# Cross-attention on one Trainium2 core: the last keys scored apart, and the value products of three rounds done together

## The chip, the cores and the metric

The kernel runs on one core of one Trainium2 chip. The metric is the device time of one execution in microseconds (us), the median of several. TensorE is called PE below, VectorE DVE, ScalarE ACT, GpSimd POOL, and the queue that issues the large transfers SP.

## The reference, cut to what matters

A decoder layer on 32 sequences of 56 rows and 256 features: self-attention, cross-attention to a context of 1500 rows, and a feed-forward part with routed low-rank experts. Each is added to its input and normalized. The change is in the cross-attention, which takes the context as keys and as values, without weights:

```python
qh = q.reshape(B, Sq, 16, 16).transpose(0, 2, 1, 3)      # 16 heads of 16, Sq = 56
kh = k.reshape(B, Sk, 16, 16).transpose(0, 2, 1, 3)      # Sk = 1500, v is the same array
scores = jnp.einsum('bhqd,bhkd->bhqk', qh, kh) / math.sqrt(16)
causal = ki <= qi + (Sk - Sq)                            # only the last 55 keys are ever masked
scores = jnp.where(causal, scores, -10000.0)
out = jnp.einsum('bhqk,bhkd->bhqd', jax.nn.softmax(scores), vh)
```

All of it is in float32.

## The kernel before

**Rounds.** `cross_attention` does one sequence (a "batch") after the other, 12 rounds for each (`HR`), numbered h = 0 to 11. The 8 pairs of heads lie in two halves `k` of 4 pairs, 32 partitions for a pair, and two pairs (`PG`) share a round: `half_round(h)` gives the half k, the pair of pairs rr, and the third of the keys g, 0 to 2. So three rounds in a row, g = 0, 1, 2, are one *group*: the same four heads against keys 0 to 499, 500 to 999 and 1000 to 1499. A batch has 4 groups, the kernel 128. The loop body covers two batches (`par` 0 and 1); it is a loop for DVE, ACT, POOL and SP, and written out for PE.

**One round.** PE works in this order:

- `maxima_scores(h, 0)` and `(h, 1)`: scores with the queries on the partitions, 500 columns, for the maxima of softmax. They run 9 rounds ahead of the rest (`job`), so on the other two row groups of the array than the keys of the round. Each result is a *unit* in one of three PSUM banks (4 to 6, `RING1`), and DVE takes its maximum (`maximum`: one reduction, and in g = 2 two more short instructions for the last 55 keys). `bank_free` lets PE write a unit only when the unit three before has been reduced.
- `keys(h)`: the scores again, now with the keys on the partitions, 4 tiles of 125 keys for each of the two pairs, 112 columns each. Pair j writes bank 2 (h mod 2) + j.
- `values`: the products of the exponentials with `cX` (values and ones) of earlier rounds, 16 short matmuls for a round on all 128 rows of the array and 32 columns each. They go into bank 7 (`O`), of which they use columns 0 to 223. Round g = 0 does those of round h - 3, g = 1 none, g = 2 those of h - 4 and h - 3.
- `shift(h)`: one matmul for each pair that adds the negative maximum to all four tiles. Its end releases `exponentials(h)` on ACT, one instruction over both banks, into one of four buffers `pT`.

In g = 2 the last tile holds the keys that can be masked. There `shift` waits for DVE's `mask`, which waits for `keys(h)` (semaphore `s_st`) and overwrites 61 partitions of tile 3. DVE does it ahead of `maximum(h, 0)`.

Twice in a batch, at h = 4 and h = 10 (`MU`), PE turns the maxima of a half (`turn_max`, a transpose ahead of the round's scores, into a bank of the ring). It waits for DVE's `largest` (done at h = 3 and h = 9) and POOL's `split`, and ACT's `place_max` copies the result to `mT`. Once in a loop body, at h = 6 of par 0, `finish` transposes the attended rows into a bank of the ring, and DVE's `inverse`, `divide`, `residual` and so on come between its maxima. ACT's `evacuate` takes bank 7 at h = 2.

The scores and values of float32 have two records for each matmul in the trace; `shift` works on rounded float32 (F32R) and has one.

Of the kernel before, what the change touches and what calls it, by code (L numbers as in the profile page):

```python
# [29 lines left out]
KT = 125  # L30
# [5 lines left out]
RG = 4  # L36
# [441 lines left out]
MU = (4, HR - 2)  # L478
# [38 lines left out]
def cross_attention(nc, a):  # L517

    with ExitStack() as ctx:
# [16 lines left out]
        pT = sb("probsT", [KT, 4, 2, RG * PR])  # L536
# [5 lines left out]
        sel = sb("sel32", [P, KT], F32R)  # L542
        fill = sb("fill", [P, 1])
# [15 lines left out]
        s_st, s_tm, s_ma, s_ex = sem("last_keys_scored"), sem("last_keys_masked"), sem("shifted"), sem("exp_ready")  # L559
        s_pv, s_aT, s_at = sem("attended"), sem("aT_ready"), sem("attended_turned")  # L560
        s_rd, s_y0, s_y, s_bn, s_ag = sem("rden2_ready"), sem("y0_ready"), sem("y2_ready"), sem("bn2"), sem("ag2")
        s_va, s_pw, s_x2 = sem("va2_ready"), sem("rstd2_ready"), sem("x2_ready")
        UB, O = 4, 7

        with nc.Block() as block:
# [89 lines left out]
            def _(pe):  # L655
                def bank_free(i, unit, first=False, begun=0):

                    n = UNITS.index(unit)
                    m, back = n - RING1, 0
                    if first and m >= 0 and UNITS[m][2] == "f":  # L660
                        m -= RING1
                    if m < 0:
                        m, back = max(p for p in range(len(UNITS)) if p % RING1 == n % RING1), 1
                    if back == 0 and m < begun:
                        return UB + n % RING1
                    par, h, kind = UNITS[m]
                    if kind == "m":
                        pe.wait_ge(s_mT, (i - back) * 4 + par * 2 + MU.index(h) + 2)
                    elif kind == "f":
# [21 lines left out]
                def turn_max(i, par, h, first=False, begun=0):  # L691

                    bank = bank_free(i, (par, h, "m"), first, begun)
                    pe.wait_ge(s_lo, i * 4 + par * 2 + MU.index(h) + 2)
                    nc.tensor.transpose(ps[:, bank, 0:PR], nh[:].bitcast(F32), cst[0:PR, 0:PR]).then_inc(s_mp, 1)
# [9 lines left out]
                def keys(i, par, h):  # L705

                    k, rr, g = half_round(h)
                    if not (isinstance(i, int) and i == 0 and par == 0 and h < 2):

                        pe.wait_ge(s_ex, i * 2 * HR + par * HR + h - 1)  # L710
                    for t in range(4):
                        for j in range(PG):
                            rows = slice(32 * (PG * rr + j), 32 * (PG * rr + j) + 32)
                            at = (g * 4 + t) * KT
                            last = nc.tensor.matmul(  # L715
                                ps[0:KT, 2 * (h % 2) + j, t * PR:(t + 1) * PR], cT[rows, par, k, at:at + KT],
                                qbd[rows, par, k, :, :].rearrange("p h n -> p (h n)"), start=(t == 0), stop=False,
                                skip_group_check=True)
                            if g == NU - 1 and t == 3:
                                last.then_inc(s_st, 1)  # L720

                def shift(i, par, h):

                    k, rr, g = half_round(h)
                    if g == 0 and rr == 0:
                        pe.wait_ge(s_mT, i * 4 + par * 2 + k + 1)
                    if g == NU - 1:
                        pe.wait_ge(s_tm, i * 8 + par * 4 + h // NU + 1)
                    for j in range(PG):
                        rows = slice(32 * (PG * rr + j), 32 * (PG * rr + j) + 32)  # L730
                        nc.tensor.matmul(ps[0:KT, 2 * (h % 2) + j, 0:RG * PR], sel[rows, :],  # L731
                                         mT[rows, k:k + 1, :].to_broadcast([32, RG, PR]), start=False, stop=True,
                                         skip_group_check=True).then_inc(s_ma, 1)

                def values(i, par, h):

                    k, rr, g = half_round(h)
                    pe.wait_ge(s_ex, i * 2 * HR + par * HR + h + 1)
                    if h < NU:
                        pe.wait_ge(s_cx, (i * 2 + par) * 2 * PIECES + (g + 1) * 2 * PIECES // NU)  # L740
                    if h == 0 and not (isinstance(i, int) and i == 0 and par == 0):
                        pe.wait_ge(s_aT, i * 2 + par)
                    for t in range(4):
                        for c in range(RG):
                            w = cX[:, par, g * 4 + t, 2 * (RG * k + PG * rr) + c, :]
                            last = nc.tensor.matmul(  # L746
                                ps[32 * c:32 * c + 32, O, (2 * k + rr) * T:(2 * k + rr + 1) * T], w,
                                pT[:, h % 4, c // 2, t * PR + c % 2 * T:t * PR + (c % 2 + 1) * T],
                                start=(g == 0 and t == 0), stop=(g == NU - 1 and t == 3), skip_group_check=True)
                    last.then_inc(s_pv, 1)  # L750

                def body(i, first, last_body):
                    for par in range(2):
                        for h in range(HR):
                            if h in MU and not (last_body and par == 1 and h == MU[1]):
                                turn_max(i, par, h, first)
# [5 lines left out]
                            if par == 0 and h == 0:  # L762
                                if first:
                                    pe.wait_ge(s_sel, 2)
# [8 lines left out]
                pe.wait_ge(s_one, 3)  # L773
                begun = UNITS.index((1, LEAD, 0))
                for h in range(LEAD, HR):
                    if h == MU[1]:
                        turn_max(-1, 1, h, begun=begun)
# [13 lines left out]
            def _(dve):  # L791
# [25 lines left out]
                def mask(i, par, h):  # L817
# [3 lines left out]
                    bank = 2 * (h % 2)  # L821
                    o = ps[64:KT, bank:bank + 2, 3 * PR:4 * PR]
# [27 lines left out]
                def aggregate(i):  # L850
                    dve.wait_ge(s_sel, 3)
# [13 lines left out]
                nc.vector.tensor_copy(sel[:], C("sel").to_broadcast([P, KT])).then_inc(s_sel, 1)  # L865
                nc.vector.tensor_copy(mx[:, :, NU + 1], C("row_start", PR).to_broadcast([PR, NP])).then_inc(s_sel, 1)
                dve.wait_ge(s_sel, 3)
# [34 lines left out]
            def _(act):  # L902
                def exponentials(i, par, h):
                    act.wait_ge(s_ma, i * 4 * HR + par * 2 * HR + 2 * h + 2)
                    if not (isinstance(i, int) and i == 0 and par == 0 and h < 4):

                        act.wait_ge(s_pv, i * 2 * HR + par * HR + h - 3)
                    bank = 2 * (h % 2)
                    nc.scalar.activation(pT[:, h % 4, :, :], ps[0:KT, bank:bank + 2, 0:RG * PR],  # L909
                                         ACT.Exp).then_inc(s_ex, 1)  # L910

                def place_max(i, par, h):
# [3 lines left out]
                    bank = UB + UNITS.index((par, h, "m")) % RING1  # L916
# [4 lines left out]
                    nc.scalar.activation(mT[:, k, :], ps[:, bank, 0:PR], ACT.Copy).then_inc(s_mT, 1)  # L921
# [9 lines left out]
                def body(i, first, last_body):  # L931
                    for par in range(2):
                        for h in range(HR):
                            if h in MU and not (last_body and par == 1 and h == MU[1]):
# [3 lines left out]
                            exponentials(i, par, h)  # L938
# [626 lines left out]
```

## Time and profile before

| | |
|---|---|
| median of 3 runs | 1415.24 us (1413.89 to 1420.2) |
| the profiled execution | 1425.01 us, of which span 1423.2 us |
| cross-attention, first to last shift | 237.8 to 1116.7 us |
| PE busy over the span | 1291.4 us (91%) |
| DVE busy | 811.5 us (57%) |
| ACT busy | 487.7 us (34%) |

Times in rows are us from the span's start unless marked ns. A busy PE is a PE with a matmul in flight; ends of matmuls are modelled, so what can be read from them is when they start. In the stretch that the change touches, the distance from one shift to the next is the clock of the kernel.

### The profile page before, as it was taken

What the parts mean: (1) busy time and instruction counts of PE and PEld (TensorE: products, weight loads), DVE (VectorE), ACT (ScalarE), POOL (GpSimd) and SP (SyncE); (2) the same over time, 40 slices, a digit from 0 to 9 for tenths busy, and PEclk for the clock granted to TensorE, in tenths of its full rate; (3) what the DMA queues carried; (4) which work ended last, traced back from release to release, by engine and by line L of the source; (5) the groups of instructions that cost most, each with busy time, mean ns of one, the idle gap of its engine ahead of it and who ended that gap; (6) DMA issues with size and microseconds to landing.
All of it is one profiled execution on the core that took longest, in us unless ns stands there. A gap on an engine that the chain in (4) does not pass through costs nothing. (4 is left out here: it accounts for less than half of the span.)

```text
span 1423.2 us, 53389 instructions
## 1 busy us (share of the span) xinstructions
PE 1291.4 (91%) x23132; PEld 898.1 (63%) x23132; DVE 811.5 (57%) x2118; ACT 487.7 (34%) x716; POOL 396.2 (28%) x838
## 2 busy tenths in 40 slices
PE   5576749999999999999999999999998799999997
PEld 2344435777777777777777777777777644545443
DVE  1577745666666666666667666676665212232323
ACT  2133321444444444444444444444443322121210
POOL 0645432211311222221231222113111044343433
PEclk9777775999999999999999999999998899999999
DMA  7300001334343343343344334344344000000000
GB/s 222 101 0 0 0 0 42 98 105 122 113 120 112 113 129 93 125 125 101 116 120 119 103 123 121 96 129 120 105 140 84 2 1 0 1 14 1 13 0 27
DMA packets 72124, 112.41 MB, mean 79 GB/s; under 512 B 8828, under 2 KB 62332, under 8 KB 71932
## 3 DMA queue, kind: packets, MB, share of 16 engines
q1 hardware_dynamic: 71932, 109.39, 25.9%
q8 instruction: 176, 2.88, 0.9%
q14 instruction: 16, 0.13, 0.0%
HBM read 107.55 MB, written 1.84 MB: 77 GB/s over the span
## 5 line engine op out<-in xcount | busy, mean ns | idle before, releaser
L803 DVE TENSOR_REDUCE mx<-ps 112x1 f32<-112x500 f32 (+1 forms) x768 | 489.4, 652 | 202.6 <-PE ps L686 200.9
L686 PE MATMUL ps<-ctxT,qbd 32*112 32x500 f32 x1536 | 581.7, 635 | 20.4 <-POOL ctx_ones L645 8.3
L909 ACT ACTIVATE probsT<-ps 125x896 f32<-125x896 f32 x384 | 352.2, 917 | 470.5 <-PE ps L731 465.0
L715 PE MATMUL ps<-qbd,ctxT 32*125 32x112 f32 x6144 | 435.9, 281 | 0.5 <-issue 0.5
L715 PEld LDWEIGHTS ps<-qbd,ctxT 32*125 32x125 f32 x6144 | 377.1, 187 | 3.0 <-issue 1.4
L686 PEld LDWEIGHTS ps<-ctxT,qbd 32*112 32x112 f32 x1536 | 185.6, 175 | 159.6 <-DVE mx L803 85.1
L746 PE MATMUL ps<-probsT,ctx_ones 125*32 125x56 f32 x12288 | 207.4, 216 | 3.1 <-issue 2.9
L746 PEld LDWEIGHTS ps<-probsT,ctx_ones 125*32 125x32 f32 x12288 | 168.6, 111 | 31.9 <-issue 4.4
L731 PE MATMUL ps<-mT,sel 32*125 32x448 f32 x768 | 179.1, 462 | 1.1 <-DVE ps L824 0.7
L1343 DVE TENSOR_TENSOR gated<-silu,ps 128x448 f32<-128x448 f32 x48 | 29.7, 618 | 181.0 <-ACT silu L1249 181.0
L602 POOL TENSOR_TENSOR nm_split<-nm,unit 112x4 fp32r<-112x4 f32 x64 | 13.3, 207 | 399.3 <-DVE nm L814 397.9
L616 POOL COPY ctx_ones<-ctxN 125x480 f32<-125x480 f32 x192 | 112.3, 585 | 0.0
L1440 POOL TENSOR_TENSOR weighted<-gated,slot_weights 128x448 f32<-128x448 f32 x48 | 55.1, 1147 | 152.5 <-DVE gated L1343 152.5
L731 PEld LDWEIGHTS ps<-mT,sel 32*125 32x125 f32 x768 | 72.0, 183 | 21.6 <-DVE ps L824 1.5
L1113 PE MATMUL ps<-x2T,w 128*128 128x448 f32 x192 | 77.1, 544 | 7.1 <-DVE gated L1343 7.0
L1249 ACT ACTIVATE silu<-ps 128x448 f32<-128x448 f32 x48 | 26.1, 544 | 163.4 <-PE ps L1124 163.4
L1124 PE MATMUL ps<-u_masked,b 128*128 128x448 f32 x192 | 76.7, 539 | 0.0
L824 DVE COPY_PREDICATED_SCALAR ps<-cst,fill 61x224 f32 x128 | 59.1, 462 | 11.0 <-issue 9.1
L592 POOL TENSOR_TENSOR qbd<-X1T,cst 128x112 f32<-128x112 f32 x64 | 22.5, 374 | 147.4 <-PE ps L731 147.3
L1113 PEld LDWEIGHTS ps<-x2T,w 128*128 128x128 f32 x192 | 35.4, 190 | 43.9 <-issue 31.7
L820 DVE MEMSET seen<- 128x1 f32 x128 | 7.6, 59 | 93.2 <-PE ps L715 91.2
L1124 PEld LDWEIGHTS ps<-u_masked,b 128*128 128x128 f32 x192 | 36.5, 190 | 35.7 <-issue 35.1
(132 smaller groups left out, 1133.3 us busy)
## 6 DMA issues: line engine op xcount, KB each, us to landing
ctxT<-in_ctxT SPq DMA_DIRECT2D x64, 750.0 KB, 7.0
ctxN<-in_ctx SPq DMA_DIRECT2D x32, 1500.0 KB
xT<-in_xT SPq DMA_DIRECT2D x1, 1792.0 KB, 9.2
X<-in_x SPq DMA_DIRECT2D x2, 896.0 KB
out<-out_rows SPq DMA_DIRECT2D x32, 56.0 KB
w<-in_w13T SPq DMA_DIRECT2D x1, 1536.0 KB, 8.0
b<-in_b13T SPq DMA_DIRECT2D x8, 96.0 KB, 8.0
w<-in_w2T SPq DMA_DIRECT2D x1, 768.0 KB, 9.6
```

The lines of the kernel that those rows point to most:

```text
L616: nc.gpsimd.tensor_copy(cX[:, par, t, 1:H, 0:DH], nat[:, par, t, 1:H, :]).then_inc(s_cx, 1)
L686: nc.tensor.matmul(ps[0:PR, bank, 0:UN], qbd[rows, npar, k, :, :].rearrange("p h n -> p (h n)"), cT[rows, npar, k, u * UN:(u + 1) * UN], s ...
L715: last = nc.tensor.matmul(ps[0:KT, 2 * (h % 2) + j, t * PR:(t + 1) * PR], cT[rows, par, k, at:at + KT], qbd[rows, par, k, :, :].rearrange( ...
L731: nc.tensor.matmul(ps[0:KT, 2 * (h % 2) + j, 0:RG * PR], sel[rows, :], mT[rows, k:k + 1, :].to_broadcast([32, RG, PR]), start=False, stop= ...
L746: last = nc.tensor.matmul(ps[32 * c:32 * c + 32, O, (2 * k + rr) * T:(2 * k + rr + 1) * T], w, pT[:, h % 4, c // 2, t * PR + c % 2 * T:t * ...
L803: nc.vector.reduce_max(mx[:, p, u:u + 1], ps[0:PR, bank, 0:free], AX.X).then_inc(s_mx, 1)
L824: nc.vector.copy_predicated(o, cst[64:KT, lo:hi].bitcast(I32).unsqueeze(1).to_broadcast([KT - 64, 2, PR]), fill[64:KT].unsqueeze(1).to_bro ...
L909: nc.scalar.activation(pT[:, h % 4, :, :], ps[0:KT, bank:bank + 2, 0:RG * PR], ACT.Exp).then_inc(s_ex, 1)
L1113: nc.tensor.matmul(ps[:, 2 * (f % 2) + v, 0:CT], w13[:, v, k, f * P:(f + 1) * P], xT[:, c % 2, k, :, :, 0:T], start=(k == 0), stop=False, ...
L1124: last = nc.tensor.matmul(ps[:, 2 * (f % 2) + v, 0:CT], b13[:, v, f * P:(f + 1) * P], um[:, c % 2, slot, v, :], start=False, stop=True, sk ...
L1343: v.tensor_tensor(pg[:, n % 3, :], si[:, n % 3, :], ps[:, 2 * (f % 2) + 1, 0:CT], ALU.mult).then_inc(s_pg, 1)
L1440: nc.gpsimd.tensor_tensor(wt[:, n % RING, :], pg[:, n % 3, :], wk[:, c % 2, slot, :], ALU.mult).then_inc(s_wg, 1)
```

## The change

It does these things, all in `cross_attention`:

- The last tile of keys of a group (tile 3 of g = 2) leaves `keys(h)` and `shift(h)`. `last_keys` scores it into the free half of bank 7, columns 224 to 447: for pair 0 at the end of round g = 0, for pair 1 in the middle of round g = 1. `shift_last` shifts it, pair 0 at the end of g = 1, pair 1 at the start of g = 2, and `last_exponentials` writes it to buffers of its own (`pL`). In each pair 1 waits for pair 0.
- `mask` moves from DVE's round g = 2 to round g = 1, still ahead of `maximum(h, 0)`.
- All `values` move to the end of round g = 2, behind its shift: rounds h - 5, h - 4, h - 3 in one stretch, behind a wait for `last_exponentials`. `pT` has six buffers.
- `turn_max` moves to the end of rounds 5 and 11, becomes an F32R matmul, and writes bank 7 in place of a bank of the ring. A loop body has 49 units of the ring in place of 53.

```diff
-MU = (4, HR - 2)
+MU = (5, HR - 1)
     for par in range(2):
         for h in range(HR):
-            if h in MU:
-                units.append((par, h, "m"))
...
-        pT = sb("probsT", [KT, 4, 2, RG * PR])
+        pT = sb("probsT", [KT, 6, 2, RG * PR])
+        pL = sb("probsT_last", [KT, 2, PG, PR])
...
+                def last_keys(i, par, h, j):
+                    k, rr, _ = half_round(h)
+                    n = i * 8 + par * 4 + h // NU
+                    begin = isinstance(i, int) and n == 0
+                    if j == 0 and h in (0, 2 * NU):
+                        pe.wait_ge(s_mT, i * 4 + par * 2 + k + 1)
+                    if j == 0 and not begin:
+                        pe.wait_ge(s_el, n)
+                        if h == NU:
+                            pe.wait_ge(s_aT, i * 2 + par)
+                    if j == 1:
+                        pe.wait_ge(s_st, n * 2 + 1)
+                    rows = slice(32 * (PG * rr + j), 32 * (PG * rr + j) + 32)
+                    nc.tensor.matmul(ps[0:KT, O, LAST + j * PR:LAST + (j + 1) * PR],
+                                     cT[rows, par, k, (NT - 1) * KT:NT * KT],
+                                     qbd[rows, par, k, :, :].rearrange("p h n -> p (h n)"),
+                                     start=(j == 0), stop=False, skip_group_check=True).then_inc(s_st, 1)
+
+                def shift_last(i, par, h, j):
+                    k, rr, _ = half_round(h)
+                    n = i * 8 + par * 4 + h // NU
+                    if j == 0:
+                        pe.wait_ge(s_tm, n + 1)
+                    else:
+                        pe.wait_ge(s_sl, n * 2 + 1)
+                    rows = slice(32 * (PG * rr + j), 32 * (PG * rr + j) + 32)
+                    nc.tensor.matmul(ps[0:KT, O, LAST + j * PR:LAST + (j + 1) * PR], sel[rows, :], mT[rows, k, :],
+                                     start=False, stop=True, skip_group_check=True).then_inc(s_sl, 1)
...
-                            keys(i, par, h)
-                            for back in ((3,), (), (4, 3))[h % NU]:
-                                if h >= back:
-                                    values(i, par, h - back)
-                                elif not (first and par == 0):
-                                    values(i - 1 + par, 1 - par, HR + h - back)
-                            shift(i, par, h)
+                            g = half_round(h)[2]
+                            if g == 0:
+                                keys(i, par, h, range(4))
+                                last_keys(i, par, h, 0)
+                                shift(i, par, h)
+                            if g == 1:
+                                keys(i, par, h, range(2))
+                                last_keys(i, par, h, 1)
+                                keys(i, par, h, range(2, 4))
+                                shift(i, par, h)
+                                shift_last(i, par, h, 0)
+                            if g == NU - 1:
+                                shift_last(i, par, h, 1)
+                                keys(i, par, h, range(3))
+                                shift(i, par, h)
+                                pe.wait_ge(s_el, i * 8 + par * 4 + h // NU + 1)
+                                older(i, par, h, 5, first)
+                                older(i, par, h, 4, first)
+                                older(i, par, h, 3, first)
+                            if h in MU and not (last_body and par == 1 and h == MU[1]):
+                                turn_max(i, par, h)
...
-                                if j == 0 and half_round(h)[2] == NU - 1:
+                                if j == 0 and half_round(h)[2] == 1:
                                     mask(i, par, h)
...
+                def last_exponentials(i, par, h):
+                    n = i * 8 + par * 4 + h // NU
+                    act.wait_ge(s_sl, n * 2 + 2)
+                    if not (isinstance(i, int) and n < 2):
+                        act.wait_ge(s_pv, i * 2 * HR + par * HR + (h // NU - 1) * NU)
+                    nc.scalar.activation(pL[:, h // NU % 2, :, :],
+                                         ps[0:KT, O, LAST:LAST + PG * PR].rearrange("p (j n) -> p j n", j=PG),
+                                         ACT.Exp).then_inc(s_el, 1)
...
+                            if half_round(h)[2] == 1:
+                                last_exponentials(i, par, h)
+                            exponentials(i, par, h)
                             if h in MU and not (last_body and par == 1 and h == MU[1]):
                                 place_max(i, par, h)
                             if h == 2 and not (first and par == 0):
                                 evacuate(i - 1 + par, 1 - par)
-                            exponentials(i, par, h)
```

`older(i, par, h, back, first)` calls `values` for round h - back, of the batch before where that is negative. `turn_max` is `matmul(ps[:, O, LAST:LAST + PR], nh, one)` with `one` the identity in F32R.

## Rows read from the trace of the kernel before

**Rows 1.** The windows view: busy us (and instructions) of each engine, granted clock, DMA.

```profile
264.00:1079.00 815.00, 794.49 (x19363) 605.67 (x19359) 556.12 (x1587) 347.05 (x447) 184.70 (x552) 1.00 0.40 118
1079.00:1089.00 10.00, 9.19 (x162) 8.09 (x162) 3.98 (x14) 2.75 (x3) 0.55 (x1) 0.50 0.35 43
```

**Rows 2.** The shift's line: durations in ns, first and last start.

```profile
L731 PE MATMUL ps<-mT,sel x768: 439/462/733, 237.8 to 1116.7; 32*125 32x448 f32 x192
```

**Rows 3.** PE's timeline over one group and into the next: start, us, operation.

```profile
664.22 0.47 PE L731 MATMUL ps<-mT,sel 32*125 32x448 f32 x2
...
665.99 0.60 PE L746 MATMUL ps<-probsT,ctx_ones 125*32 125x56 f32 x32
666.52 0.47 PE L731 MATMUL ps<-mT,sel 32*125 32x448 f32 x2
666.52 0.68 PE L686 MATMUL ps<-ctxT,qbd 32*112 32x500 f32 x2
666.82 0.48 PE L715 MATMUL ps<-qbd,ctxT 32*125 32x112 f32 x6
667.03 0.58 PE L686 MATMUL ps<-ctxT,qbd 32*112 32x500 f32 x2
...
667.62 0.45 PE L731 MATMUL ps<-mT,sel 32*125 32x448 f32 x2
...
668.39 0.69 PE L715 MATMUL ps<-qbd,ctxT 32*125 32x112 f32 x8
...
669.45 0.99 PE L746 MATMUL ps<-probsT,ctx_ones 125*32 125x56 f32 x64
670.37 0.47 PE L731 MATMUL ps<-mT,sel 32*125 32x448 f32 x2
...
673.19 0.29 PE L695 MATMUL ps<-cst,nm_split 112*128 112x112 f32 x1
673.41 0.68 PE L686 MATMUL ps<-ctxT,qbd 32*112 32x500 f32 x2
```

**Rows 4.** DVE's timeline over the same group.

```profile
667.65 1.26 DVE L803 TENSOR_REDUCE mx<-ps 112x1 f32<-112x500 f32 x2 [0.83 <-PE ps L686]
669.73 0.06 DVE L820 MEMSET seen<- 128x1 f32 x1 [0.81 <-PE ps L715]
...
670.16 0.61 DVE L803 TENSOR_REDUCE mx<-ps 112x1 f32<-112x445 f32 x1
```

**Rows 5.** The waits view, 264 to 1076 us: us in total, times, longest.

```profile
PEld ps L686 <- DVE mx L803: 76.8, 118, 0.8
```

**Rows 6.** ACT's timeline over the same stretch.

```profile
667.13 0.92 ACT L909 ACTIVATE probsT<-ps 125x896 f32<-125x896 f32 x1 [1.38 <-PE ps L731]
...
674.10 0.26 ACT L921 ACTIVATE mT<-ps 128x112 fp32r<-128x112 f32 x1
```

**Rows 7.** PE's timeline where no maxima are scored any more.

```profile
1103.47 1.13 PE L715 MATMUL ps<-qbd,ctxT 32*125 32x112 f32 x16
```

**Rows 8.** Groups of instructions, 400 to 900 us: busy us, mean ns of one.

```profile
L715 PE MATMUL ps<-qbd,ctxT 32*125 32x112 f32 x3502 | 243.9, 277 | 0.0
```

**Rows 9.** PE's timeline around the finish of a batch pair.

```profile
580.68 0.47 PE L731 MATMUL ps<-mT,sel 32*125 32x448 f32 x2
581.08 0.66 PE L701 MATMUL ps<-cst,aT 128*128 128x128 f32 x4
...
584.55 0.68 PE L686 MATMUL ps<-ctxT,qbd 32*112 32x500 f32 x2 [0.43 <-DVE y L837]
...
588.39 0.47 PE L731 MATMUL ps<-mT,sel 32*125 32x448 f32 x2
```

**Rows 10.** PE's timeline at the turn of the loop body.

```profile
677.25 0.47 PE L731 MATMUL ps<-mT,sel 32*125 32x448 f32 x2
...
680.22 0.47 PE L731 MATMUL ps<-mT,sel 32*125 32x448 f32 x2
```

**Rows 11.** PE's timeline at the one long hole of the cross-attention.

```profile
1079.81 0.98 PE L746 MATMUL ps<-probsT,ctx_ones 125*32 125x56 f32 x32 [2.68 <-issue]
```

More of the change, by code:

```diff
@@ L542, in cross_attention @@
         sel = sb("sel32", [P, KT], F32R)
+        one = sb("ident_rounded", [PR, PR], F32R)
         fill = sb("fill", [P, 1])
@@ L666, in bank_free @@
                     par, h, kind = UNITS[m]
-                    if kind == "m":
-                        pe.wait_ge(s_mT, (i - back) * 4 + par * 2 + MU.index(h) + 2)
-                    elif kind == "f":
+                    if kind == "f":
                         pe.wait_ge(s_y0, i - back)
@@ L689, in maxima_scores, with turn_max @@
                                      ).then_inc(s_u[j], 1)
-                def turn_max(i, par, h, first=False, begun=0):
-                    bank = bank_free(i, (par, h, "m"), first, begun)
+                def turn_max(i, par, h):
                     pe.wait_ge(s_lo, i * 4 + par * 2 + MU.index(h) + 2)
-                    nc.tensor.transpose(ps[:, bank, 0:PR], nh[:].bitcast(F32), cst[0:PR, 0:PR]).then_inc(s_mp, 1)
+                    nc.tensor.matmul(ps[:, O, LAST:LAST + PR], nh[:], one[:], start=True, stop=True,
+                                     skip_group_check=True).then_inc(s_mp, 1)
                 def finish(i, bank):
@@ L703, in finish, with keys @@
                     last.then_inc(s_at, 1)
-                def keys(i, par, h):
+                def keys(i, par, h, tiles):
                     k, rr, g = half_round(h)
-                    if not (isinstance(i, int) and i == 0 and par == 0 and h < 2):
+                    if tiles[0] == 0 and not (isinstance(i, int) and i == 0 and par == 0 and h < 2):
                         pe.wait_ge(s_ex, i * 2 * HR + par * HR + h - 1)
-                    for t in range(4):
+                    for t in tiles:
                         for j in range(PG):
@@ L722, in shift @@
                 def shift(i, par, h):
                     k, rr, g = half_round(h)
+                    tiles = RG if g < NU - 1 else RG - 1
                     if g == 0 and rr == 0:
                         pe.wait_ge(s_mT, i * 4 + par * 2 + k + 1)
-                    if g == NU - 1:
-                        pe.wait_ge(s_tm, i * 8 + par * 4 + h // NU + 1)
                     for j in range(PG):
                         rows = slice(32 * (PG * rr + j), 32 * (PG * rr + j) + 32)
-                        nc.tensor.matmul(ps[0:KT, 2 * (h % 2) + j, 0:RG * PR], sel[rows, :],
-                                         mT[rows, k:k + 1, :].to_broadcast([32, RG, PR]), start=False, stop=True,
+                        nc.tensor.matmul(ps[0:KT, 2 * (h % 2) + j, 0:tiles * PR], sel[rows, :],
+                                         mT[rows, k:k + 1, :].to_broadcast([32, tiles, PR]), start=False, stop=True,
@@ L747, in values, with older @@
                                 ps[32 * c:32 * c + 32, O, (2 * k + rr) * T:(2 * k + rr + 1) * T], w,
-                                pT[:, h % 4, c // 2, t * PR + c % 2 * T:t * PR + (c % 2 + 1) * T],
+                                p[:, c // 2, at + c % 2 * T:at + (c % 2 + 1) * T],
                                 start=(g == 0 and t == 0), stop=(g == NU - 1 and t == 3), skip_group_check=True)
                     last.then_inc(s_pv, 1)
+                def older(i, par, h, back, first):
+                    if h >= back:
+                        values(i, par, h - back)
+                    elif not (first and par == 0):
+                        values(i - 1 + par, 1 - par, HR + h - back)
                 def body(i, first, last_body):
@@ L820, in mask @@
                     nc.vector.memset(seen[:], 0.0)
[L821 to L822 removed]
+                    o = ps[64:KT, O, LAST:LAST + PG * PR].rearrange("p (j n) -> p j n", j=PG)
                     lo, hi = CONST["last_keys"]
@@ L920, in place_max @@
                         act.wait_ge(s_ma, (i * 4 + m - 1) * HR)
-                    nc.scalar.activation(mT[:, k, :], ps[:, bank, 0:PR], ACT.Copy).then_inc(s_mT, 1)
+                    nc.scalar.activation(mT[:, k, :], ps[:, O, LAST:LAST + PR], ACT.Copy).then_inc(s_mT, 1)
                 def evacuate(i, par):
```

28 lines of the change are left out of this document (14 added, 14 removed).

## The prediction

> **What bounds the kernel now.** I read the windows first, to see which engine fills the stretch that changes and whether its clock is whole; then PE's timeline of one group, DVE's of the same, and the waits; last the places where the pattern breaks. In 264 to 1079 us PE has a matmul in flight for 794.49 of 815 us at granted clock 1.00, DVE 556 us, ACT 347 us [rows 1]. That looks bound by PE. But the shifts run from 237.8 to 1116.7 us, 384 rounds [rows 2], so 878.9 us or 6.87 us for each of the 128 groups, and the timeline shows what is in them.
>
> The group with shifts at 664.22, 666.52, 667.62 and 670.37 takes 6.15 us, in rounds of 2.30, 1.10 and 2.75 [rows 3]. After the shift at 666.52 the next keys start 0.30 later: PE went straight on. After the one at 667.62 they start at 668.39, 0.77 later, so 0.47 us are lost. The reader is to see why: DVE's first reduction starts at 667.65 [rows 4], and the keys 0.74 after it. The unit (h, 1) may only be written when unit (h - 1, 0) is reduced, and the keys stand behind it in PE's order. The same happens after the g = 2 shift. Weight loads of the maxima's scores sat idle 76.8 us for DVE's reductions in 118 waits [rows 5]. So PE's stream and this handshake with three banks share the bound, and a saving of PE's work is worth only what the handshake leaves of it.
>
> Where the pattern breaks: a group with a turned maximum takes 6.88 us (670.37 to 677.25) [rows 3, 10], the finish group 7.71 (580.68 to 588.39) [rows 9], and the first round of a loop body 2.97 instead of 2.30 (677.25 to 680.22) [rows 10]. A pair of batches is 4 x 6.15 + 4 x 6.88 + 1.56 + 0.67 = 54.35 us; 16 of them make 870, the rest is the slow start and the hole at 1077.
>
> **The change part by part.** Less switching: values in one stretch instead of two. A stretch of one round takes 0.53 to the next shift (665.99 to 666.52), one of two rounds 0.92 (669.45 to 670.37), so a round of values is 0.39, and a stretch adds 0.14 at its end [rows 3]. At its start: 16 records of keys end 1.13 after the first [rows 7], the last one 0.28 long [rows 8], so the last starts at 0.85, in seven steps of 0.12; values start at 1.06 (668.39 to 669.45), 0.21 after it [rows 3], 0.09 more than a step. One stretch less saves 0.23 us of PE's stream per group, 29 us over 128.
>
> Whether that arrives, I walk through a plain group of the new order. Zero is the start of unit (0) of round g = 0.
> - Its second record starts 0.51 later (666.52, 667.03), DVE's reduction 0.62 after that (667.65), and unit (1) of g = 1 with its keys 0.74 later (668.39) [rows 3, 4]: **1.87**. PE meanwhile does the keys of g = 0, the last keys of pair 0 (two records, 0.24) and the shift, done by 1.4. It waits. Before, values lay here and hid most of it.
> - The last keys of pair 1 are the fifth and sixth record of their row group: five steps, 0.61, so 2.48. The last key of a g = 2 started at 668.39 + 0.85 = 669.24, DVE's memset of `mask` at 669.73, 0.48 later, and the reduction behind it 0.43 after that (670.16) [rows 3, 4]: 3.39. That reduction is unit (0) of g = 1, now queued behind the mask. Unit (1) of g = 2 waits for it, another 0.74: **4.13**. The shift of pair 0's last tile waits for the mask too, but is free at some 3.6, before that.
> - Behind 4.13: the last shift of pair 1, keys of three tiles, the shift. A shift of 448 columns held the next key back 0.30 (666.52 to 666.82) [rows 3]; for 112 columns I take 0.16 (bounds 0 and 0.30). Then five steps, 0.61 (0.54 if the weights are ready), and 0.25 for the shift of 336 columns and the switch (bounds 0.14 and 0.45). Together **1.02**, bounds 0.85 and 1.3. Beside it the values wait for the last exponentials: 0.61 from shift to ACT (666.52 to 667.13), about 0.35 for 224 columns between 0.26 for 112 and 0.92 for 896 [rows 3, 6], 0.06 back to PE: at most 1.02, just covered. The long exponentials of g = 1 come behind that on ACT, until about 6.0, and are needed a round later.
> - Three rounds of values and the switch: 3 x 0.39 + 0.14 = **1.31**.
>
> The period is 1.87 + 2.26 + 1.02 + 1.31 = 6.46 us, 0.31 more than the plain 6.15. DVE has done g = 2's units by about 6.2, so no unit waits at the start of the next group.
>
> The turned maximum: before, 0.73 us more for its group (6.88 less 6.15), most of it waiting for `largest` and `split` and the late units behind it. After, its input is ready two rounds earlier, and only the matmul stays: 0.22 (673.19 to 673.41) [rows 3]; bounds 0.15 and 0.5, as the values come ahead of it. ACT's copy of 0.26 lies beside the keys that follow; without that cover it would add 0.9. Over a plain-and-turned pair of groups: 13.03 before, 13.14 after.
>
> The finish: from its start to the first unit of h = 7, which waits for `divide`, 3.47 us (581.08 to 584.55) [rows 9]. In the walk it starts at 0.22 with the turned maximum before it and replaces the 1.87: 0.22 + 3.47 + 2.26 + 1.02 + 1.31 is 8.28, 1.6 over a plain group with the turn, as before (1.56). The loop turn: with 53 units unit (0, 1) shared its bank with the very last one; with 49, unit (0, 0) does, but the values lie between. I take its 0.67 as gone, hidden under 1.3 us of values; bounds 0 and 0.67.
>
> A pair of batches is then 8 x 6.46 + 4 x 0.22 + 1.6 = 54.16, against 54.35: 0.2 less, 3 us in 16. In the last batch 9 rounds have no maxima; there PE was not waiting and now waits for mask and exponentials, some 0.4 us in each of 3 groups, 1 us. The memory traffic, its queue and POOL's work keep their triggers (shifts and values of whole batches). Net: 1425.0 less 2 to 3. The median of three runs is 10 us under the profiled one; the same difference gives 1412.5.
>
> A rule on shared banks speaks against the change. What the rows show: keys of both pairs, in two banks, go side by side, 16 records in 1.13 us. The Trainium skill ("TensorEngine Tiling (Array Packing)", Gotcha 1: PSUM Pressure) states that different row tiles cannot write one bank at the same time, and here both pairs share bank 7, one behind the other. No row here shows two row groups in one bank. With the serial part on the path the sum would be 0.24 us a group, 31 us, higher; by the walk it is not on the path.
>
> **The rivals.** (1) *The saved switch arrives whole.* For it: PE is busy 97% of the stretch. It needs the waits at 1.87 and 4.13 to be shorter than walked, as if reductions came as early as before. Against: the reduction of unit (0) cannot start before its scores end. 128 x 0.23 = 29 us less: 1386. (2) *Slower: the last exponentials arrive late.* Place: the wait ahead of the values. My cover is thin, 1.02 against 1.02. If ACT needs the full 0.61 and its fixed part is larger (0.45 for 224 columns), and the shift itself waits for its partner's end, the values start 0.15 to 0.2 late: 19 to 26 us, 1435. It decides from 0.08 us on (10 us in 128). (3) *The last keys are serial on the path*: 1443. For it, the four small waits; against, 0.4 us of idle PE before 1.87. (4) *The clock falls.* After a hole of 2.68 us [rows 11] the granted clock was 0.50, the level of 1.2 GHz, for 10 us [rows 1]. The new waits are under 0.6 us, as the present ones are, which left it at 1.00. With a tenth of the stretch at 0.50 it would be some 40 us more.
>
> **How the numbers follow.** The walk 0.50, its own range 1400 to 1424; rival 1 0.22; rival 2 0.17; rival 3 0.07; rival 4 0.04. A measurement here tells about 0.5%, 7 us, from no change. Of the walk 0.10 falls below 1408, 0.38 within, 0.02 above 1422. Faster is 0.22 + 0.10 = 0.32, same 0.38, slower 0.02 + 0.28 = 0.30. Cases of both signs have most of the chance, so the range runs from rival 1 to rival 2: 1387 to 1436.
>
> **What would show it.** Plain groups of 6.4 to 6.5 us from shift to shift of g = 2, groups before a turned maximum 0.2 longer; PE idle or only at maxima's scores for 0.4 us before the keys of g = 1, and again before those of g = 2; no wait of the turned maximum; `mask` in g = 1, 0.5 after the last keys. Values that start right behind the g = 2 shift speak for the walk, a hole there with ACT as releaser for rival 2, plain groups under 6.2 for rival 1. What would make it wrong most easily is the 1.02, which no row shows whole: 0.1 us is 13 us.

## The result and the profile after

The changed kernel takes 1608.7 us (median of 4 runs, 1599.3 to 1610.5) against 1416.0 for the kernel before: ratio 1.134, 95% interval 1.131 to 1.137. It is 193 us slower, where the prediction had 1412 and a range up to 1436.

The windows view of the changed kernel, in the columns of [rows 1]:

```profile
300.00:1290.00 990.00, 883.34 (x19454) 703.42 (x19447) 548.17 (x1570) 345.42 (x560) 178.92 (x537) 0.88 0.30 94
```

Two things differ. PE has a matmul in flight for 89% of the stretch, 97% before; and the granted clock is 0.88. In the traces of this case it takes only the values 1.00 and 0.50, 2.4 and 1.2 GHz, so 0.88 means the lower level for 24% of the time. In [rows 1] it was 1.00.

PE's timeline of the changed kernel over a plain group at full clock, from one turned maximum on:

```profile
549.99 0.32 PE L694 MATMUL ps<-ident_rounded,nm_split 112*128 112x112 f32 x1
550.24 0.68 PE L686 MATMUL ps<-ctxT,qbd 32*112 32x500 f32 x2
...
552.10 0.69 PE L715 MATMUL ps<-qbd,ctxT 32*125 32x112 f32 x8
552.61 0.58 PE L686 MATMUL ps<-ctxT,qbd 32*112 32x500 f32 x1
...
552.75 0.27 PE L735 MATMUL ps<-qbd,ctxT 32*125 32x112 f32 x1
...
553.95 0.31 PE L750 MATMUL ps<-mT,sel 32*125 32x112 f32 x1 [0.29 <-DVE ps L873]
553.96 1.23 PE L686 MATMUL ps<-ctxT,qbd 32*112 32x500 f32 x3
554.53 0.31 PE L750 MATMUL ps<-mT,sel 32*125 32x112 f32 x1
...
555.03 0.58 PE L686 MATMUL ps<-ctxT,qbd 32*112 32x500 f32 x1
...
555.31 0.39 PE L761 MATMUL ps<-mT,sel 32*125 32x336 f32 x1
556.17 1.29 PE L779 MATMUL ps<-probsT,ctx_ones 125*32 125x56 f32 x88 [0.46 <-ACT probsT_last L969]
...
557.49 0.68 PE L686 MATMUL ps<-ctxT,qbd 32*112 32x500 f32 x2
```

DVE's and ACT's timelines beside it:

```profile
553.36 0.06 DVE L870 MEMSET seen<- 128x1 f32 x1 [0.73 <-PE ps L735]
...
553.80 1.99 DVE L853 TENSOR_REDUCE mx<-ps 112x1 f32<-112x500 f32 x3
```

```profile
555.76 0.36 ACT L969 ACTIVATE probsT_last<-ps 125x224 f32<-125x224 f32 x1 [2.88 <-PE ps L750]
```

The reader can lay the walk beside it. From unit (0) of g = 0 (550.24) to the keys of g = 1 (552.10) is 1.86, forecast 1.87. From there to unit (1) and the last shift of g = 2 (554.53) is 2.43, forecast 2.26. From there to the values (556.17) is 1.64, forecast 1.02. The values with their switch (to 557.49) are 1.32, forecast 1.31. A group is 7.25 us, where the plain group of [rows 3] has 6.15.

In the 1.64 the last shift starts at 554.53, and ACT's last exponentials at 555.76, 1.23 later. For the long shift of before it was 0.61 [rows 3, 6]. What happens at 555.61 instead is the end of unit (g = 2, 1), whose second record starts at 555.03 and lasts 0.58. ACT starts 0.15 after it, and 0.15 is also the median over the groups at full clock (the unit's end is modelled, ACT's start is not). The unit stands ahead of the small shift in program order, on other rows of the array. The values wait for ACT, though the shift of g = 2 came at 555.31.

The waits view of the changed kernel, 300 to 1290 us:

```profile
PEld ps L686 <- DVE mx L853: 91.7, 217, 0.6
PEld ps L779 <- ACT probsT_last L969: 79.9, 116, 0.8
...
PEld ps L750 <- DVE ps L873: 66.0, 115, 0.6
PE ps L779 <- ACT probsT_last L969: 50.1, 115, 0.5
...
PE ps L750 <- DVE ps L873: 33.3, 114, 0.3
PEld ps L686 <- DVE y L886: 24.0, 15, 1.6
PE ps L686 <- DVE y L886: 19.7, 15, 1.3
```

A PEld row is a weight load that waits, and matmuls can be in flight beside it; in a PE row nothing is. Two of these waits have no row before the change: the values' for the last exponentials and the last shift's for the mask. The turned maximum's wait is gone, as forecast. How much more PE stands idle shows in the same window of both kernels, before first:

```profile
300.00:1000.00 700.00, 683.40 (x16697) 520.98 (x16684) 479.63 (x1374) 298.60 (x384) 159.84 (x477) 1.00 0.39 116
```

```profile
300.00:1000.00 700.00, 622.93 (x13742) 495.34 (x13736) 390.61 (x1119) 243.87 (x395) 129.19 (x387) 0.89 0.29 94
```

How much is waits and how much the clock: medians of the groups that ran wholly at 1.00 make 60.4 us for a pair of batches (7.50, 7.25, 8.95, 7.25, 7.50, 7.25, 7.42, 7.25; the fourth, which had no such group in this run, is taken from a later one), against 54.5 before. 5.9 x 16 is 94 us. The spans of the two profiled executions differ by 185.5 us (1608.7 less 1423.2). The other 91 are what is left over, and they are put down to the clock: ahead of the first shift of g = 2 and behind the last one the two traces differ by under 2 us each.

### The profile page after: what moved, and what is told of

Same layout as the page of the kernel before. It is cut to its first block and busy times, and to the rows that moved or that the text cites. A ratio compares the mean times of both kernels' runs of the same rounds, so it can differ in the third digit from the quotient of the medians.

```text
span 1608.7 us, 54520 instructions
## 1 busy us (share of the span) xinstructions
PE 1391.5 (87%) x23388; PEld 1004.8 (62%) x23388; DVE 811.0 (50%) x2119; ACT 488.6 (30%) x844; POOL 395.1 (25%) x838
## 5 line engine op out<-in xcount | busy, mean ns | idle before, releaser
L686 PE MATMUL ps<-ctxT,qbd 32*112 32x500 f32 x1536 | 636.1, 699 | 29.8 <-DVE y L886 19.7
L715 PE MATMUL ps<-qbd,ctxT 32*125 32x112 f32 x5632 | 499.9, 303 | 3.4 <-issue 3.4
L715 PEld LDWEIGHTS ps<-qbd,ctxT 32*125 32x125 f32 x5632 | 427.6, 207 | 5.2 <-issue 4.5
L960 ACT ACTIVATE probsT<-ps 125x896 f32<-125x896 f32 (+1 forms) x384 | 314.0, 856 | 243.3 <-PE ps L761 243.3
L761 PE MATMUL ps<-mT,sel 32*125 32x448 f32 (+1 forms) x768 | 245.4, 448 | 0.0
L779 PEld LDWEIGHTS ps<-probsT,ctx_ones 125*32 125x32 f32 x11264 | 188.0, 132 | 85.4 <-ACT probsT_last L969 84.4
L969 ACT ACTIVATE probsT_last<-ps 125x224 f32<-125x224 f32 x128 | 45.7, 357 | 396.3 <-PE ps L750 320.5
L761 PEld LDWEIGHTS ps<-mT,sel 32*125 32x125 f32 x768 | 141.5, 200 | 0.0
L750 PE MATMUL ps<-mT,sel 32*125 32x112 f32 x256 | 81.5, 318 | 35.3 <-DVE ps L873 35.1
L735 PE MATMUL ps<-qbd,ctxT 32*125 32x112 f32 x512 | 99.4, 274 | 0.0
L750 PEld LDWEIGHTS ps<-mT,sel 32*125 32x125 f32 x256 | 46.9, 183 | 71.6 <-DVE ps L873 70.2
L735 PEld LDWEIGHTS ps<-qbd,ctxT 32*125 32x125 f32 x512 | 79.2, 194 | 0.0
```

Source lines behind the costliest of these rows:

```text
L686: nc.tensor.matmul(ps[0:PR, bank, 0:UN], qbd[rows, npar, k, :, :].rearrange("p h n -> p (h n)"), cT[rows, npar, k, u * UN:(u + 1) * UN], s ...
L715: last = nc.tensor.matmul(ps[0:KT, 2 * (h % 2) + j, t * PR:(t + 1) * PR], cT[rows, par, k, at:at + KT], qbd[rows, par, k, :, :].rearrange( ...
L735: nc.tensor.matmul(ps[0:KT, O, LAST + j * PR:LAST + (j + 1) * PR], cT[rows, par, k, (NT - 1) * KT:NT * KT], qbd[rows, par, k, :, :].rearra ...
L750: nc.tensor.matmul(ps[0:KT, O, LAST + j * PR:LAST + (j + 1) * PR], sel[rows, :], mT[rows, k, :], start=False, stop=True, skip_group_check= ...
L761: nc.tensor.matmul(ps[0:KT, 2 * (h % 2) + j, 0:tiles * PR], sel[rows, :], mT[rows, k:k + 1, :].to_broadcast([32, tiles, PR]), start=False, ...
L779: last = nc.tensor.matmul(ps[32 * c:32 * c + 32, O, (2 * k + rr) * T:(2 * k + rr + 1) * T], w, p[:, c // 2, at + c % 2 * T:at + (c % 2 + 1 ...
```

## The experiments

Group times below are medians over the groups of 300 to 1000 us in which the clock was 1.00 throughout, from shift to shift of g = 2. "Clock" is the mean granted clock of 300 to 1000 us; in the changed kernel it is 0.89 there, the lower level for 23% of the time.

**The last shift ahead of the units.**

```diff
+                            g = half_round(h)[2]
+                            if g == NU - 1:
+                                shift_last(i, par, h, 1)
                             if not (last_body and par == 1 and h >= LEAD):
                                 for j in range(PG):
                                     maxima_scores(i, par, h, j, first)
...
                             if g == NU - 1:
-                                shift_last(i, par, h, 1)
                                 keys(i, par, h, range(3))
```

> The changed kernel with one move: in round g = 2 the last shift of pair 1 stands ahead of the two units of that round instead of behind them. Theory A (the end of a short matmul is only signalled when the matmuls ahead of it in program order have ended): in the changed kernel the last exponentials start 0.15 us after the end of unit (g = 2, 1), 1.2 us after the shift's start. With the move they start some 0.5 to 0.6 us after the shift's start, the values no longer wait for ACT, and a plain group goes from 7.25 to about 6.65 us at full clock, 77 us in all. Theory B (the granted clock falls because PE stands idle in these waits): it is then 1.2 GHz for well under the present 24% of the stretch, up to 99 us more; together about 1435 to 1500 us. Rival C (ACT or the shared bank is slow for this small piece, whatever stands ahead): exponentials still start over 1 us after the shift, time within 1% of 1608.

1453.4 us, ratio 1.028 (1.023 to 1.032). Its PE and ACT timelines:

```profile
502.38 0.68 PE L750 MATMUL ps<-mT,sel 32*125 32x112 f32 x2 [0.25 <-DVE ps L874]
502.75 0.86 PE L686 MATMUL ps<-ctxT,qbd 32*112 32x500 f32 x2
...
503.63 0.40 PE L761 MATMUL ps<-mT,sel 32*125 32x336 f32 x2
503.97 0.26 PE L779 MATMUL ps<-probsT,ctx_ones 125*32 125x56 f32 x4
```

```profile
503.10 0.36 ACT L970 ACTIVATE probsT_last<-ps 125x224 f32<-125x224 f32 x1 [1.23 <-PE ps L750]
```

The two small shifts start at 502.38 and 502.75 (their row runs to 503.06). ACT starts 0.35 after the second starts; the median over the groups at full clock is 0.43, where the changed kernel has 1.23. The values follow the shift by 0.34 and wait for nobody. Plain groups are 6.62 us, and a pair of batches is 4.9 us shorter at full clock, 78 us in all, the 77 expected. The clock is 0.98, so of the 155 us gained the other 77 are put down to the clock. Theory A holds and rival C falls. Theory B fits this run, but the run does not test it alone. PE still stands idle for 1.31 us in each finish group, and the clock fell behind 6 of the 13 in this window.

**The same order, a shorter unit.**

```diff
-                    nc.tensor.matmul(ps[0:PR, bank, 0:UN],
+                    wide = UN if u < NU - 1 or j == 0 else UN // 2
+                    nc.tensor.matmul(ps[0:PR, bank, 0:wide],
...
-                                     cT[rows, npar, k, u * UN:(u + 1) * UN], start=True, stop=True
+                                     cT[rows, npar, k, u * UN:u * UN + wide], start=True, stop=True
```

It leaves out half of the scores of one unit in six, so it is a probe and no version to use.

> The changed kernel, its order of instructions untouched, but the scores of unit (g = 2, 1) are computed for the first 250 of 500 columns only (DVE still reduces 500, the others are left over from earlier units), so two records of 0.21 us of columns are 0.10 us each. Theory A: the signal of the last shift comes with the end of that unit, so the last exponentials still start 0.15 us after the unit's end, and 0.82 instead of 1.23 us after the shift's start, or a little more where another matmul ahead becomes the latest; plain groups at full clock lose up to 0.42 us, from 7.25 to some 6.85. Rival C (the small shift itself is slow to be signalled or the bank is held): the lag stays 1.23 us.

One execution: 1506.0 us beside 1419.8 for the kernel before. Its timelines:

```profile
706.29 0.31 PE L751 MATMUL ps<-mT,sel 32*125 32x112 f32 x1
...
706.58 0.37 PE L687 MATMUL ps<-ctxT,qbd 32*112 32x250 f32 x1
```

```profile
707.10 0.36 ACT L970 ACTIVATE probsT_last<-ps 125x224 f32<-125x224 f32 x1 [2.47 <-PE ps L751]
```

The unit ends at 706.95, ACT starts 0.15 later, 0.81 after the shift (both are the medians too): the lag followed the unit's length, with nothing moved. Plain groups 6.83 us. So the late signal is the end of the matmul ahead in program order. The Trainium skill ("TensorE: Matmul & The Clock Gate", Part 3, The mechanism) says that matmuls start and end in program order, without reordering. For the ends, the 0.15 us in both kernels agree. For the starts the records of the changed kernel do not: the small shift starts at 554.53, and the second record of the unit ahead of it in program order at 555.03.

**Values together, last keys left where they were**, on the kernel before.

```diff
-                            for back in ((3,), (), (4, 3))[h % NU]:
+                            for back in ((), (), (5, 4, 3))[h % NU]:
...
-                    if not (isinstance(i, int) and i == 0 and par == 0 and h < 4):
-                        act.wait_ge(s_pv, i * 2 * HR + par * HR + h - 3)
+                    if not (isinstance(i, int) and i == 0 and par == 0 and h < 6):
+                        act.wait_ge(s_pv, i * 2 * HR + par * HR + h - 5)
```

> The kernel before with only the second part of the change: all values of three rounds in round g = 2, between its keys and its shift, six exponential buffers; last keys, mask, turned maximum and ring as before. If doing the values together is itself what costs (long stretches without scores, maxima starved): at or above 1440 us. By a walk like that of the prediction: values 1.31 to the shift; unit 1 of g = 0 waits for the masked unit, keys of g = 1 for unit 0, keys of g = 2 for the late unit of g = 1: a plain group of some 5.75 to 6.0 us instead of 6.15, so 1365 to 1400 us, and the clock stays at 1.00. If it is the clock that suffers from waits of 0.8 us on the maxima, the granted clock falls here too.

1471.6 us, ratio 1.036 (1.029 to 1.043), clock 0.92. The plain group is 5.63 us instead of 6.15, better than the walk; but a group with a turned maximum takes 7.27 (6.88 before) and the finish group 8.10. The waits view, 300 to 1000 us:

```profile
PE ps L695 <- DVE mx L803: 39.8, 36, 1.5
...
PE ps L695 <- POOL nm_split L605: 15.7, 12, 1.5
```

The turned maximum still stands at round 4 and now comes too early for its input. My expectation of 1365 to 1400 missed that. A pair of batches is 54.4 us at full clock, as before (54.5), so the 54 us that this kernel is slower go with the clock. This part of the change gains in plain groups, and loses it by the waits of other steps and the low clock beside them.

**A unit to fill the wait.** Unit 0 of the next group ahead of the wait for the last exponentials.

```diff
                                 for j in range(PG):
-                                    maxima_scores(i, par, h, j, first)
+                                    if j == 1 or half_round(h)[2] > 0 or (first and par == 0 and h == 0):
+                                        maxima_scores(i, par, h, j, first)
...
                                 shift(i, par, h)
+                                next_unit(i, par, h, first, last_body)
...
                                 pe.wait_ge(s_el, i * 8 + par * 4 + h // NU + 1)
```

> The changed kernel with unit 0 of the next group scored ahead of the wait for the last exponentials, so the wait stays but PE works in it. Theory A: the wait of the values stays as long as it is. Since the unit's reduction is then done during the values, keys of g = 1 start some 0.45 us earlier: plain groups about 6.8 us at full clock, 58 us less in all. Theory B: low-clock share falls clearly below 24%, as each group has some 1 us less idle PE: 1460 to 1550 us in all. If the clock is not tied to idle time, the share stays about 24% and the time is near 1550.

1545.4 us, ratio 1.088 (1.083 to 1.093). Plain groups 6.50, better than the 6.8 expected; ACT's lag behind the last shift stayed at 1.23 us. The clock is 0.90, hardly above the 0.89 of the changed kernel in the same window, so the filled wait alone doesn't keep it up, and theory B's size missed here. The edit also made a new wait, in which PE itself is idle:

```profile
PE ps L686 <- DVE mx L869: 16.0, 22, 1.1
```

Of the 13 times that the clock fell in this window, 7 come with or behind such a wait at the start of a loop body. So this run is no clean test of theory B.

It does show something of the mask. PE's and DVE's timelines in a plain round g = 1:

```profile
332.50 0.58 PE L686 MATMUL ps<-ctxT,qbd 32*112 32x500 f32 x2
...
332.94 0.27 PE L735 MATMUL ps<-qbd,ctxT 32*125 32x112 f32 x1
```

```profile
333.30 0.06 DVE L884 MEMSET seen<- 128x1 f32 x1 [0.37 <-PE ps L735]
```

Here the units end at 333.08, ahead of the last key (333.21), and DVE's memset starts 0.36 after that key's start (median 0.35).

**Two moves.** The last shift as above, and in g = 1 unit 1 behind the last keys of pair 1.

```diff
                             if g == 1:
                                 keys(i, par, h, range(2))
                                 last_keys(i, par, h, 1)
+                                if not (last_body and par == 1 and h >= LEAD):
+                                    maxima_scores(i, par, h, 1, first)
                                 keys(i, par, h, range(2, 4))
```

> e1's move, and in round g = 1 unit 1 goes behind the last keys of pair 1, so these keys and the mask no longer stand behind the wait for unit 0's reduction, nor the end of the last keys behind the end of unit 1. Theory A: DVE's mask starts about 0.5 us after the last keys' start (0.62 in the changed kernel), and some 0.6 us earlier in the group; unit 1 of g = 2 and all behind it come earlier by as much. Plain groups 5.8 to 6.1 us at full clock, below the 6.15 of the kernel before; with the clock at 1.00 about 1330 to 1400 us. If mask and reductions were not the chain, it equals e1.

1385.6 us, ratio 0.977 (0.972 to 0.982): a little faster than the kernel before. Plain groups 5.93, with a turned maximum before them 6.10, the finish group 8.36; clock 0.95. Its windows around one finish group, and PE's timeline in it:

```profile
480.00:508.00 28.00, 27.30 (x757) 22.93 (x753) 20.17 (x56) 14.11 (x23) 8.12 (x25) 1.00 0.41 124
508.00:512.20 4.20, 2.89 (x84) 2.36 (x71) 2.46 (x9) 1.41 (x3) 1.55 (x5) 1.00 0.85 207
512.20:530.00 17.80, 17.27 (x369) 14.84 (x371) 11.67 (x34) 6.17 (x11) 1.67 (x5) 0.81 0.23 80
```

```profile
512.14 0.67 PE L686 MATMUL ps<-ctxT,qbd 32*112 32x500 f32 x1 [1.31 <-DVE y L889]
```

The full clock lasts up to a hole of 1.31 us, in which PE waits for `divide` behind the maxima of h = 6, and it goes down behind it. From 300 to 1000 us the clock falls nowhere else: it does so in 10 of the 13 finish groups. This points at the next edit.

**Two moves, and the finish first on DVE.**

```diff
-                FINAL = {(FIN, 0): inverse, (FIN, 1): divide, (FIN + 1, 0): residual, (FIN + 1, 1): stats,
+                FINAL = {(FIN + 1, 0): residual, (FIN + 1, 1): stats,
...
+                                if par == 0 and not first and (h, j) == (FIN, 0):
+                                    inverse(i - 1)
+                                    divide(i - 1)
                                 if scored:
                                     maximum(i, par, h, j)
```

> The two moves of the last but one experiment, and DVE does inverse and divide of the finished rows ahead of the maximum of unit (6, 0), not behind it. There the finish group took 8.36 us at full clock, with a wait of 1.3 us for divide, and the low clock (8.8% of the stretch) stood only in and behind such groups. Theory B (granted clock follows the holes in PE's work): the group goes to about 6.7 us, 25 us in all, and the low share to near 0, some 30 us more: about 1330 us. If the clock falls for another reason, the low share stays near 9% and the time is about 1360.

1337.4 us, ratio 0.944 (0.941 to 0.947), the fastest. Its window:

```profile
300.00:1000.00 700.00, 682.82 (x18649) 577.85 (x18647) 526.38 (x1516) 333.94 (x537) 174.40 (x521) 1.00 0.44 129
```

The finish group is 6.56 us, plain groups are unchanged at 5.93, and the clock is 1.00: 1.8 us in 15 loop bodies are 27 us, and the other 21 of the 48 gained are put down to the clock.

**The finish first, alone,** on the kernel before as a control, and on the changed kernel, with the same edit.

> Control: the kernel before with only inverse and divide ahead of unit (6, 0). Finish group 7.71 to about 6.8 us, 14 us less in 15 loop bodies: 1403 us, clock unchanged at 1.00.

1407.8 us, ratio 0.993 (0.991 to 0.995): 10 us less; finish group 6.82 instead of 7.71, clock 1.00.

> The changed kernel with only inverse and divide ahead of unit (6, 0). It takes away the longest hole of a pair of batches and nothing of the waits in every group. Full-clock finish group from 8.95 to about 8.0 us, 14 us in all. If the low clock starts at that hole, its share falls from 24% to under 10% and the time to about 1540; if the waits of every group (mask and last exponentials) bring it down too, the share stays at 15 to 25% and the time is 1580 to 1600.

1556.5 us, ratio 1.098 (1.094 to 1.101). The finish group is 7.89 at full clock, 16 us in all, and the time 52 us shorter. The clock rises to 0.93 and no further (14% of the window at 1.2 GHz, 23% in the changed kernel), which lies between the two cases that I had set up. The largest hole accounts for a part of the low clock. The waits of every group bring it down too: the clock fell 27 times in this window, in every one of the eight groups of a loop body, and nearly always with no hole over 0.47 us in the group ahead.

**Values together, turned maximum at rounds 5 and 11, finish first,** on the kernel before, without last keys in the value bank.

```diff
-MU = (4, HR - 2)
+MU = (5, HR - 1)
...
-                            for back in ((3,), (), (4, 3))[h % NU]:
+                            for back in ((), (), (5, 4, 3))[h % NU]:
```

The finish edit and the six buffers are as above.

> No last keys in the value bank: the kernel before with all values in round g = 2 ahead of its shift, the turned maximum at the start of rounds 5 and 11, and inverse and divide ahead of unit (6, 0). With the values alone plain groups were 5.62 us, but groups with a turned maximum 7.27 and the finish group 8.1, and the clock was low for 15% of the stretch. If the waits for POOL's split and for divide are what cost there, turned groups go to some 5.9 and the finish group to 6.3, 47 us for a pair of batches instead of 54.5, and the clock stays up: about 1300 us. If the low clock comes from the 0.8 us waits on the maxima in every group, it stays and the time is about 1360.

1349.9 us, ratio 0.954 (0.950 to 0.958), clock 1.00. Plain groups 5.63, groups with the turned maximum 6.32 (one of the four 6.61) where 5.9 was expected, finish group 6.40. So 68 of the 81 us that the best version gains over the kernel before come without the last keys set apart, 10 of them by the finish alone. Weight loads wait for maxima in each group here too, but PE has a matmul in flight for 98% of the window (688.78 of 700 us), and the clock stayed up.

**The unit ahead of the values, on the best version,** with the last keys of pair 1 one tile earlier.

> The fastest version so far (two moves and the finish order), with unit 0 of the next group ahead of the values, and the last keys of pair 1 as second tile of round g = 1 instead of third. Reductions of unit 0 then lie beside the values. If the plain group of 5.93 us is held by the chain over mask and reduction, it goes to 5.6 to 5.75 us, 23 to 40 us less: about 1305. If it is held by PE's own stream, nothing changes (1337).

1494.9 us, ratio 1.053 (1.049 to 1.056), clock 0.93; plain groups 6.42 instead of 5.93, the opposite of what I expected. PE's timeline:

```profile
623.16 0.40 PE L761 MATMUL ps<-mT,sel 32*125 32x336 f32 x2
623.51 1.09 PE L686 MATMUL ps<-ctxT,qbd 32*112 32x500 f32 x2
624.52 1.34 PE L779 MATMUL ps<-probsT,ctx_ones 125*32 125x56 f32 x88
```

The values start 1.36 us after the shift, not 0.34. The unit now stands between the two, and the values, on all 128 rows of the array, start only as it ends (624.60, modelled). The low clock has a cause of its own beside that: as with the filled wait, PE is idle at the start of a loop body for up to 1.6 us, waiting for a reduction, and all 11 falls of the clock stand in that group.

## Why the prediction was wrong

**The step that failed** is the cover of the last exponentials, "at most 1.02, just covered". Its terms were 0.61 from the shift to ACT, 0.35 and 0.06. The last two held (0.36, 0.05). The first measured 1.23, because the signal of the last shift came only with the end of unit (g = 2, 1), and for 128 groups the 0.62 make 79 us. I took the lag from a shift that was itself the last to end (666.99, modelled; ACT starts 0.14 later) [rows 3, 6]. Moving the shift ahead of the units gave 0.43 and 78 us back, and a shorter unit gave 0.81. So the mechanism is shown twice, by order and by length. The walk had named this place as its thinnest, with ACT as the cause; the wait was for PE's own unit.

**The mask.** I had 0.48 from the last key to the memset; the median is 0.62 (here 552.75 to 553.36), and 2.43 for 2.26 in the whole step. There unit (g = 1, 1) stood ahead and ended at 553.19, 0.17 before the memset. The same cause fits, and the kernel with the filled wait bears it out: where the units ended ahead of the last key, the lag was 0.35. The other 0.03 of the step are not explained.

**The clock.** Rival 4 had 0.04 with the argument that the new waits are as short as the present ones, "which left it at 1.00". The clock was down for 24% of the stretch, 91 us. Two things were wrong in it. The present waits were mostly of weight loads, with matmuls in flight beside them: of 300 to 1000 us PE itself was idle for 17 us before and for 77 after. And the single hole of 2.68 us [rows 11] was no bound: a hole of 1.31 us was followed by the low clock in the two-moves version, and waits of 0.3 and 0.46 us of idle PE in each group sufficed without it, in the changed kernel with the finish first. Removing all of them brought the clock back: 0.89 in the changed kernel, 0.98 with the shift moved, 1.00 with all three edits. The Trainium skill ("TensorE: Matmul & The Clock Gate", Part 1: The HAM clock gate) says that the throttled state is the default and activity releases it; these three agree. The order is not strict: two moves leave PE less idle than one, and the clock was 0.95 against 0.98, as it fell behind the same hole of 1.31 us 10 times in 13 and not 6. What decides whether it falls behind a given hole stays open.

**Rival 2** named the right place and side; its price, 0.15 to 0.2 us a group, was too small by a factor of three to four, as its cause was another, and I let the clock stay independent of it.

**What held.** The bound is shared by PE's stream and the handshake with DVE. The walk's first step (1.87, measured 1.86), the values (1.31, measured 1.32), the turned maximum without a wait at 0.25 us (0.22 forecast), the pair-1 keys waiting for pair 0 off the path, and the gone loop-turn cost (the first group of a loop body takes 7.50 us, and so does the first of its second batch). The finish step was 1.45 over such a group, 1.6 forecast. The first shift waited for the mask with 0.29 us of idle PE and started at 3.71 in the walk's time (553.95), where the walk had some 3.6.

**What follows for the change**: both its parts are sound in time, and the order within rounds was not. With two instructions moved and one wait of the finish removed, the same change gives 0.944 of the kernel before, and 0.950 of the kernel before with the same finish first (1337.4 to 1407.8). What the last keys set apart are worth by themselves no run isolates: the best version is 12 us below the one without them, which differs from it in the place of the shift too.

## What to carry to other kernels

A short matmul on which another engine waits belongs ahead of the long ones, even where these run on other rows of the array: here its signal came with the end of what was ahead of it in program order. Price a new wait twice, once as time and once as a hole that can halve PE's clock, and look first for the largest hole in the period, which may be an old one. When a step is moved, walk also the steps that stay where they were, as the turned maximum here.

## What the runs showed of the hardware that I had not expected

- ACT, which waited for the end of a matmul of 112 columns on 32 rows, started 1.23 us after that matmul's start behind two units of 500 columns, 0.81 behind one of 500 and one of 250, and 0.43 ahead of them.
- The granted clock went to 0.50 behind a hole of 1.31 us (two moves), with matmuls in flight for 98% of the 28 us up to 508 (27.30 of 28.00).
- With that hole removed from the changed kernel, it still stood at 0.50 for 14% of 300 to 1000 us, with idle times of 0.3 and 0.46 us in every group.
- The values, on 128 rows, directly behind a unit of 500 columns on 32 rows started 1.36 us after the shift instead of 0.34.
